# Two message-passing layers on one core: one edge tile in 54 fetched row by row through the queues of SyncE and ScalarE

**Profile.** One profiled execution on the slowest core, in us unless ns is written; L12 is line 12 of the kernel. 1 busy time (PEld: TensorE's weight loads), 2 busy tenths in 40 slices (PEclk: granted clock), 3 DMA queues, 4 the chain that ended last, 5 costly groups with the idle time before them and its releaser, 6 DMA issues.

```text
span 3885.3 us, 121831 instructions
## 1 busy us (share of the span) xinstructions
PE 3593.0 (92%) x41545; PEld 3180.9 (82%) x41545; DVE 2433.5 (63%) x6163; ACT 509.8 (13%) x1191; POOL 2912.2 (75%) x3079
## 2 busy tenths in 40 slices
PE   7888889899999999999799999999999999999998
PEld 6888778888888888888687777777788888888887
DVE  6656556556666666666465566655566666666665
ACT  2000000001111111111111111111122221222122
POOL 7777777777777777777677777777777777777776
PEclk9999999999999999999899999999999999999999
DMA  6555555555555555555333333333333333333333
GB/s 169 141 136 141 136 140 140 140 137 150 151 149 152 147 149 148 153 147 149 86 78 78 79 78 78 79 78 78 79 84 87 85 85 87 85 85 85 86 85 75
DMA packets 508924, 436.28 MB, mean 112 GB/s; under 512 B 163464, under 2 KB 459378, under 8 KB 508626
## 3 DMA queue, kind: packets, MB, share of 16 engines
q0 software_dynamic: 147360, 251.69, 26.6%
q10 hardware_dynamic: 185546, 112.77, 10.6%
q1 hardware_dynamic: 175935, 70.68, 7.7%
HBM read 410.72 MB, written 24.06 MB: 112 GB/s over the span
## 4 chain that ended last, share of the span: by engine, by line
POOL 40%; issue 25%; PE 22%; DMA 7%; SPq 2%; DVE 2%; ACTq 1%; DVEq 1%; POOLq 1%; ACT 1%
POOL work L268 40%; PE psum_all L1075 10%; PE psum_all L323 5%; PE psum_all L327 4%; DMA work<-in_x,idx 3%; PE psum_all L457 2%; DMA work<-y_dram,idx 1%; DMA work<-in_src 1%; SPq L760 1%; DMA idx<-in_src 1%; DVEq L192 1%; DMA work<-in_x 1%; DVE work L282 0%; PE psum_all L476 0%; ACT work L416 0%
## 5 line engine op out<-in xcount | busy, mean ns | idle before, releaser
L268 POOL DMA_INDIRECT work<-y_dram,idx x1563 | 1482.7, 949 | 495.1 <-issue 445.0
L268 POOL DMA_INDIRECT work<-in_x,idx x1507 | 1428.5, 948 | 459.5 <-issue 431.6
L323 PE MATMUL psum_all<-work 128*128 128x128 f32 x6252 | 939.8, 287 | 224.0 <-DVE work L313 98.1
L323 PEld LDWEIGHTS psum_all<-work 128*128 128x128 f32 x6252 | 807.4, 194 | 380.0 <-DVE work L313 167.5
L1075 PE MATMUL psum_all<-work 128*128 128x160 f32 x5488 | 872.6, 309 | 0.2
L1075 PEld LDWEIGHTS psum_all<-work 128*128 128x128 f32 x5488 | 774.3, 192 | 19.7 <-issue 2.9
L309 DVE TENSOR_TENSOR work<-psum_all,work 128x384 f32<-128x384 f32 x521 | 290.7, 558 | 639.0 <-DMA work<-y_dram,idx 635.2
L1148 PE MATMUL psum_all<-fc,work 100*128 100x192 f32 x3126 | 650.5, 345 | 0.0
L1148 PEld LDWEIGHTS psum_all<-fc,work 100*128 100x128 f32 x3126 | 496.2, 190 | 90.9 <-issue 90.9
L1301 DVE TENSOR_TENSOR work<-work,psum_all 128x768 f32<-128x768 f32 (+1 forms) x476 | 437.5, 919 | 164.5 <-PE psum_all L1075 152.3
L1008 ACT ACTIVATE work<-psum_all 100x384 f32<-100x384 f32 x521 | 255.1, 490 | 1322.3 <-PE psum_all L1125 1302.4
(11 more groups left out here) (107 smaller groups left out, 1365.9 us busy)
## 6 DMA issues: line engine op xcount, KB each, us to landing
work<-in_x ACTq DMA_DIRECT2D x448, 240.0 KB
work<-y_dram,idx POOLq DMA_INDIRECT x1563
work<-in_x,idx POOLq DMA_INDIRECT x1507
rad_dram<-work SPq DMA_DIRECT2D x261, 45.0 KB
work<-rad_dram SPq DMA_DIRECT2D x521, 22.5 KB
work<-rad_dram SPq DMA_DIRECT2D x521, 15.0 KB
work<-rad_dram SPq DMA_DIRECT2D x521, 7.5 KB
work<-in_radial SPq DMA_DIRECT2D x87, 90.0 KB
```

The costliest lines, as they stand in the source:

```text
L268: pool.indirect_dma_start(gat[q][:, k, :], None, table, bass.IndirectOffsetOnAxis(idx[h][:, t:t + 1], 0)).then_inc(landed[q], 16)
L323: pe.matmul(bank[0].rearrange("p (j n) -> p j n", j=4), rows[:, k, 0:P], hots[:, k, 1:5, :], start=(k == 0), stop=(k == K - 1))
```

**Old kernel.**

| what | value |
| --- | --- |
| timed executions, median (lowest to highest) | 3899.14 us (3889.41 to 3901.19) |
| the profiled execution's own time, and its span | 3887.15 us, 3885.3 us |
| TensorE busy | 92% of the span |
| GpSimd (POOL) busy | 75% |
| VectorE busy | 63% |
| ScalarE busy | 13% |
| chain that ended last, by engine | POOL 40%, issue 25%, PE 22%, DMA 7% |
| share of 16 DMA engines in the slices of layer 0, of layer 1 | 0.5 to 0.6, 0.3 |

**Reference program.**

```python
# layer 0: rows of x
ss, vv = s[src], v[src]
out0 = C0 * (ss * e0 @ W1 + dot * INV3 @ W2)
out1 = C1 * (p3 + p4 + p5)
m_agg = segment_sum(concat(out0, out1), dst, n)
x = layernorm(x + layer0)
# layer 1: rows of y = linear(x), weights w from a two-layer radial network
h = relu(edge_length_embedded @ W_fc1 / sqrt(10)) * sqrt(2)
w = h @ W_fc2 / sqrt(100)
y0, y1 = l0[edge_src], l1[edge_src]
m0, m1, m2, m3 = ...      # w times y times edge attributes
s0..s3 = segment_sum(m0..m3, edge_dst, N)
x = layernorm(x + layer1)
```

**Patch.** In each of the 13 early runs of both layers, the third tile of the run's last block is no longer gathered by GpSimd. SyncE and ScalarE fetch 64 of its 128 rows each, every row by a DMA of its own (640 bytes), in slots of 12 or 16 rows (SyncE, layer 0) and 8 rows (ScalarE, and SyncE in layer 1). The row numbers of a slot come into registers by one load, from a small buffer that a DMA fills once in a run. So an early run has 51 gathers in layer 0 (52 before) and 53 in layer 1 (54 before); late runs have 52 and 54 as before. The last block of such a run is put into a seventh buffer, `gat_run`, in the late runs too. In layer 1 the three radial DMAs of a block become one, which reads the 30 rows of a block three times and writes 90 rows of `rad` (60 before), and `fc1` has 90 rows to match. In layer 0 SyncE's radial stores and loads stand at another place in its order, and VectorE makes the four split steps in the last two blocks of an iteration. In layer 1 all engines' loops are unrolled over runs of three iterations.

```diff
...
 GROUPS = [range(lo, min(lo + 3, NT)) for lo in range(0, NT, 3)]
 PICK_HALF = 2 * RUN - 1
+BY_SP, BY_ACT = range(2)
+ROWS = (64, 64)
+EARLY_RUNS = (EARLY - 1) // RUN
+LEFT_OUT = ((K, PICKED), (1, 0))
+
+
+def slots(*counts):
+
+    at, lo = {}, 0
+    for n, point, rows in counts:
+        at[n, point] = (lo, rows)
+        lo += rows
+    return at
+
+
+SLOTS = (
+    (slots((0, 0, 12), (0, 1, 12), (1, 0, 12), (1, 1, 12), (2, 0, 16)),
+     slots(*((n, q, 8) for n in range(RUN) for q in (0, 2, 4) if n < 2 or q < 4))),
+    (slots(*((n, q, 8) for n in range(RUN) for q in (0, 2, 4) if n < 2 or q < 4)),
+     slots(*((n, q, 8) for n in range(RUN) for q in (0, 2, 4) if n < 2 or q < 4))),
+)
...
-        rad = [carve(BE // 2, 6 * NB).bitcast(BF16) for _ in range(U)]
+        rad = [carve(BE // 2, 9 * NB).bitcast(BF16) for _ in range(U)]
+        gat_run = by_edge_tile(D)
+        used[0] = -(-used[0] // 8) * 8
+        row_idx = [carve(n, 1).bitcast(I32) for n in ROWS]
 
         pick_rows = [work[:, shared0 + 480 + 480 * n:shared0 + 960 + 480 * n].rearrange("p (r d) -> p r d", d=D) for n in range(3)]
         pick_hot = [work[:, prod0 + 768 * n:prod0 + 768 * n + 768].rearrange("p (r e) -> p r e", r=3) for n in range(2)]
         pick_diag = work[:, prod0 + 1536:prod0 + 1792].rearrange("p (k e) -> p k e", k=PICKED)
...
         def iterations(engine, body, ending, found=None, before_flags=lambda: None, run=1):
 
-            def chunks(b, lo, tile):
+            def chunks(b, lo, tile, by_row=False):
                 for n in range(run):
-                    body(lo + n, False, False, None if tile is None else tile + n, (n, b) if run > 1 else None)
+                    body(lo + n, False, False, None if tile is None else tile + n, (n, b, by_row) if run > 1 else None)
 
             runs, late_runs = (EARLY - 1) // run, (ITERS - 1 - EARLY) // run
             assert (EARLY - 1) % run == 0
             body(0, True, False, None, None)
             with engine.Fori(0, runs) as b:
-                chunks(b, b * run + 1, None)
+                chunks(b, b * run + 1, None, True)
             before_flags()
...
             g = group_of(pick, q)
             return [] if g is None else [g, g + 1] if g == len(GROUPS) - 2 else [g]
 
-        def landed_by(i, s, pick):
-
-            if s < U - 1 or pick == ():
+        def gat_of(pick, q):
+
+            return gat_run if picking(pick, q) else gat[q]
+
+        def landed_by(layer, i, s, pick):
+
+            soon, late = LEFT_OUT[layer]
+            if s < U - 1:
                 return i * (16 * K) + 16 * K
             if pick is None:
-                return (i + 1) * 16 * K - i // RUN * 16 * PICKED
-            n, b = pick
-            return b * (16 * (RUN * K - PICKED)) + (16 * K * (n + 2) - 16 * PICKED * (n == RUN - 1))
-
-        def refill_indices(sp, i, h, loaded, landed, pick):
+                return (i + 1) * 16 * K - (EARLY_RUNS * 16 * soon + (i // RUN - EARLY_RUNS) * 16 * late if i else 0)
+            n, b, by_row = pick
+            if by_row:
+                return b * (16 * (RUN * K - soon)) + (16 * K * (n + 2) - 16 * soon * (n == RUN - 1))
+            return b * (16 * (RUN * K - late)) + (16 * K * (n + 2) - 16 * late * (n == RUN - 1) - EARLY_RUNS * 16 * (soon - late))
+
+        def refill_indices(sp, layer, i, h, pick):
 
             for s in range(3 * h, 3 * h + 3):
-                wait_apart(sp, landed[s], landed_by(i, s, pick))
-            sp.dma_start(idx[h][:], a["src"][bass.ds(i * 2 + (2 + h), 1)].rearrange("o p t -> (o p) t")).then_inc(loaded[h], 16)
-
-        def gather_block(pool, i, q, first, table, loaded, landed, freed, skipped=0):
+                wait_apart(sp, gathered[layer][s], landed_by(layer, i, s, pick))
+            sp.dma_start(idx[h][:], a["src"][bass.ds(i * 2 + (2 + h), 1)].rearrange("o p t -> (o p) t")).then_inc(idx_loaded[layer][h], 16)
+
+        def row_numbers(engine, by, layer, i, pick):
+
+            if not pick[2]:
+                return
+            lo = (0, ROWS[BY_SP])[by]
+            engine.dma_start(row_idx[by], a["src"][bass.ds(i * 2 + PICK_HALF, 1), lo:lo + ROWS[by], H - 1:H].rearrange("o p t -> o (p t)"),
+                             allow_slow_non_contiguous=True)\
+                  .then_inc(row_idx_loaded[layer][by], 16)
+
+        def fetch_rows(engine, by, layer, i, pick, point, table, freed):
+
+            lo, n = SLOTS[layer][by].get((pick[0], point), (0, 0)) if pick is not None and pick[2] else (0, 0)
+            if n and lo == 0:
+                wait_apart(engine, row_idx_loaded[layer][by], pick[1] * 16 + 16)
+                wait_apart(engine, freed, i * U)
+            if n:
+                _, rows = nc.values_load_multi_w_load_instructions(
+                    row_idx[by][0:1, lo:lo + n], engines=[(SP, ACTIVATION)[by]], min_val=0, max_val=N - 1,
+                    skip_runtime_bounds_check_because="an edge's source is a node")
+                for e, row in enumerate(rows, (0, ROWS[BY_SP])[by] + lo):
+                    engine.dma_start(gat_run[e:e + 1, K - 1, :], table[bass.ds(row, 1), :]).then_inc(rows_landed[layer][by], 16)
+
+        def wait_rows(engine, layer, pick):
+
+            for by in (BY_SP, BY_ACT) if pick[2] else ():
+                wait_apart(engine, rows_landed[layer][by], pick[1] * (16 * ROWS[by]) + 16 * ROWS[by])
+
+        def gather_block(pool, i, q, first, table, loaded, landed, freed, pick, tiles=range(K)):
             h = q // 3
             if q % 3 == 0:
                 wait_apart(pool, loaded[h], i * 16 + 16)
             if not first:
 
                 wait_apart(pool, freed, i * U + (q + 1 - U))
-            for k in range(skipped, K):
+            for k in tiles:
                 t = q % 3 * K + k
-                pool.indirect_dma_start(gat[q][:, k, :], None, table, bass.IndirectOffsetOnAxis(idx[h][:, t:t + 1], 0)).then_inc(landed[q], 16)
+                pool.indirect_dma_start(gat_of(pick, q)[:, k, :], None, table, bass.IndirectOffsetOnAxis(idx[h][:, t:t + 1], 0)).then_inc(landed[q], 16)
 
         def attr(t):
 
...
         def load_radial(sp, dst, c, semaphore):
 
-            for lo, n in ((0, 3), (3, 2), (5, 1)):
-                sp.dma_start(dst[lo * NB:(lo + n) * NB, :], rad_dram[bass.ds(c, 1), 0:n].rearrange("o m b e -> (o m b) e"))\
-                  .then_inc(semaphore, 16)
+            sp.dma_start(dst,
+                         rad_dram[bass.ds(c, 1), :].rearrange("o m b e -> o (m b) e").to_broadcast([3, 3 * NB, BE])).then_inc(semaphore, 16)
 
         def weighted_rows(dve, z, w, y):
 
...
                     if pick is not None and pick[0] == 0:
                         sp.dma_start(pick_idx, a["src"][bass.ds(i * 2 + PICK_HALF, 1)].rearrange("o p t -> (o p) t")[:, 2 * K:2 * K + PICKED])\
                           .then_inc(pick_idx_loaded, 16)
+                        row_numbers(sp, BY_SP, 0, i, pick)
                     if not last:
-                        refill_indices(sp, i, 0, idx_loaded[0], gathered[0], pick)
+                        refill_indices(sp, 0, i, 0, pick)
+                    if tile is not None:
+                        nodes0.load(sp, tile, a["x"])
+                    if not first:
+                        radial_out(i - 1)
+                        radial_in(i)
+                    if not last:
+                        fetch_rows(sp, BY_SP, 0, i, pick, 0, a["x"], summed[0])
                     else:
                         sp.wait_ge(pick_done, PICK_CREDIT + RUNS * len(GROUPS))
                         for n, t in enumerate(LAST):
                     if first:
                         sp.dma_start(rel[:, SOON:].bitcast(I32), a["dst_tiles"][:, SOON:]).then_inc(rel_rest_loaded, 16)
                         sp.dma_start(sh[:, SOON:], a["sh"][:, SOON:]).then_inc(sh_rest_loaded, 16)
-                    if tile is not None:
-                        if not early(tile, 1):
-                            nodes0.store(sp, tile - 1)
-                        nodes0.load(sp, tile, a["x"])
                     if not last:
-                        refill_indices(sp, i, 1, idx_loaded[0], gathered[0], pick)
-                    radial_out(i)
+                        refill_indices(sp, 0, i, 1, pick)
+                    if tile is not None and not early(tile, 1):
+                        nodes0.store(sp, tile - 1)
                     if not last:
-                        radial_in(i + 1)
+                        fetch_rows(sp, BY_SP, 0, i, pick, 1, a["x"], summed[0])
+                    else:
+                        radial_out(i)
                     if last and tile is not None:
                         nodes0.store(sp, tile)
                 def ending():
                     for s in range(U):
-                        sp.wait_ge(gathered[0][s], landed_by(ITERS - 1 - (s >= LASTQ), s, None))
+                        sp.wait_ge(gathered[0][s], landed_by(0, ITERS - 1 - (s >= LASTQ), s, None))
```

(86 more changed lines are left out.)

**Estimate beforehand.** The prediction took GpSimd's gather queue to bound both layers where the change acts: 3899 - 32.5 us for 26 gathers + 4 us of small delays = 3870 us, 8 times in 10 between 3850 and 3902 us.

**After the run.** New time over old: 0.9959, so close to no change.

| | median | lowest to highest | ratio to before |
| --- | --- | --- | --- |
| before, timed beside it | 3900.16 us | 3889.41 to 3902.63 | |
| changed | 3882.51 us | 3880.57 to 3885.60 | 0.9959 (0.9946 to 0.9971) |

The change makes the kernel 0.41% faster, about 16 us, clear of noise. The forecast was 3870 us, 29 us won by its sum.

What follows compares the result with a forecast made beforehand.

Steps and rivals of the forecast that it cites:

- GpSimd's queue sets the pace in both layers: Where the change acts, GpSimd starts one gather each 1.25 us, idling before it nearly all for issue; TensorE can follow 1.9%.
- 26 gathers x 1.25 us = 32.5 us, less 4 us of small delays: One gather fewer in 13 runs of each layer takes 32.5 us off the path; small delays take back 4 us.
- Row slots fit on SyncE's and ScalarE's queues: A slot of 8 rows takes about 4.4 us, 64 rows some 35 us of a run of about 67 us, either queue.
- The fear of 0.78 us for each issue: Slots of 7.6 us make relus late for TensorE in layer 1: about 3960 us; slower by over 0.3% had chance 0.13.
- ScalarE's later relu is hidden, and SyncE saves two radial issues in each block: In layer 1 a slot delays the next relu about 1.2 us, hidden by its one-block lead; SyncE issues two radial DMAs fewer.
- Longer loop bodies and the wide radial load fit into 4 us of small delays: Delays around slots, fuller DMA engines and longer loop bodies cost 4 us together; radial loads counted only as two issues saved.

**Why the prediction was right in its mechanism and nearly half of the gain was lost.**

The main cause of the outcome: 26 gathers of GpSimd are gone from the path, worth 28 us net, and 12 us of that are lost again, because the edits that come along lead more gathers of layer 1 into a VectorE operation that holds them up. The kernel got 0.41% faster (3900.16 to 3882.51 us; 0.29 to 0.54%), inside the range of 3850 to 3902 us; the forecast of the likeliest case was 3870 us. The loss of 12 us was not among the forecast's terms; the range was wide enough to hold it.

- **GpSimd's queue sets the pace in both layers: right.** The idle time ahead of a gather is 305 ns before and after, nearly all issue, in every stretch. Where it is put down to TensorE, it is no longer than 0.4 us, so GpSimd never waited long for the engines that use its rows, even where these became uneven.
- **26 gathers x 1.25 us = 32.5 us, less 4 us of small delays: right for this part of the change.** The changed kernel without its row DMAs, GpSimd gathering all, took 3905.73 us (ratio 1.0031 to the kernel before). With them it has 0.9959: 0.72%, 28 us. With the hold-ups all but taken away in both (by an edit of VectorE's product, below), the changed kernel took 3854.49 us and the one before 3882.89 us: 28.4 us.
- **Row slots fit on SyncE's and ScalarE's queues: right, at about the price reckoned.** A slot of 8 rows was put at 4.4 us; in layer 1 it lasts 4.37 us on SyncE and 4.05 us on ScalarE (median, from the start of the register load to the end of the last DMA). Its parts differ: a row takes 0.37 to 0.41 us of its queue, a register load of 8 numbers 0.73 us on ScalarE (1.4 us was taken from VectorE's loads). The fear of 0.78 us for each issue did not come true. (That case was put at 3960 us; its own terms, 156 us less a third, give 3870 + 104 = 3974 us.) Here are the register loads and ScalarE's issue (min/median/max ns), in the changed kernel:

```profile
L307 ACTq TENSOR_LOAD <-work x208: 564/727/1316, 43.5 to 2784.8; - x104
L307 SPq TENSOR_LOAD <-work x169: 688/962/1732, 44.4 to 2787.2; - x169
...
L311 ACTq DMA_DIRECT2D work<-y_dram x832: 217/218/782, 1923.4 to 2788.6; - x167
```

- **ScalarE's later relu is hidden, and SyncE saves two radial issues in each block: right for the relu, too rosy for SyncE.** In the first half of layer 1 TensorE never waited for ScalarE, but 60 times for radial rows from SyncE's queue (77.0 us, up to 3.2 us at once). Without the row DMAs there are no such waits. They cost no time that shows, since GpSimd sets the pace.
- **Longer loop bodies and the wide radial load fit into 4 us of small delays: this step failed.** The forecast put the loop bodies, fuller DMA engines and delays around slots at 4 us together, and named the radial load only for the two issues that it saves. The loops and the load, with the other edits that come along, cost 12 us (0.31%, 0.19 to 0.42%). Either alone costs about as much: the unrolled loops of layer 1 put into the kernel before made it 0.26% slower (0.16 to 0.36%), the wide radial load 0.39% (0.25 to 0.54%).
- **How they cost it.** The prediction looked at what each engine's queue has room for, and not at what VectorE's operations do to GpSimd's while they run. In layer 1 VectorE multiplies the one-hots of a block with its edge attributes, 0.56 us, and reads both inputs from SBUF. When a gather starts while this product runs, the gather lasts longer by what is left of the product, less about 0.13 us: 1.30 us instead of 0.95 with 0.48 us left. In the kernel before VectorE waited for the gathers' rows in most blocks (513 of its 521, 636 us in all; 356 in the changed kernel) and so ran in a fixed place of their cadence. In the half without node work 86% of the products started 600 to 800 ns behind a gather's start, where they end ahead of the next one or just behind its start; in the changed kernel 27% do. In the kernel before only 37 gathers of layer 1 were over 990 ns, leaving out its first and last iteration. With the unrolled loops alone the first product of an iteration with node work slides from 246 to 1119 ns (median); with the wide load alone the time between products spreads by 771 ns (107 before). In the changed kernel 112 gathers are over 990 ns, 22 us above the median (5 before, so 16 more; the timed runs say 12).
- **What shows the cause.** With the plain one-hots in PSUM, so that the product has one input in SBUF, VectorE's rhythm stayed as uneven, but 28 long gathers were left, none of them in a product, and the kernel took 3854.49 us, 0.9899 of the kernel before against 0.9959 without that edit. The sum closes: the same edit wins 23 us in the changed kernel and 10 us in the kernel before, so the hold-ups took 13 us more in the changed kernel, next to the 12 us measured with its row DMAs left out.

Here is who waited for the gathers of layer 1 (us in total, times): VectorE's product of the gathered rows, in the kernel before and then in the changed one.

```profile
  DVE work L309: 636.4, 513
...
  DVE work L367: 488.8, 356
```

The Trainium skill says on its page "SBUF — State Buffer", section "Who interferes with whom", that "a DVE instruction with two SBUF inputs contends with a GpSimd instruction that reads SBUF", and that one with at most one SBUF input, outside the two-port modes, does not; it says that `tensor_tensor`, the product's operation, has no such mode. DVE is VectorE. The trace agrees on both counts (1.30 us beside the product from `work` and `sh`, 0.95 us beside the same product from PSUM). The same section infers that a `tensor_tensor` leaves the making of DMA descriptors alone, since that writes; for the indirect gathers here the measurement says otherwise at their start, up to 0.39 us each. A gather also reads its row numbers from `idx` in SBUF, which would put it under the first rule; which of its steps is held is not shown.

Why the wide load makes VectorE uneven stays open. TensorE waits for radial rows in the early half of layer 1 of the changed kernel (2000 to 2700 us; in total, times, longest):

```profile
PE psum_all L1206 <- DMA work<-rad_dram: 62.7, 47, 3.2
```

But this wait comes with the row DMAs on SyncE's queue and not with the wide load: with the three narrow loads in its place it is still 53.4 us in 43 waits, and without the row DMAs there is none, though VectorE is uneven all the same. The row DMAs may move VectorE too: beside the narrow loads 90 gathers of the early half are over 990 ns, and 11 in the kernel before with the unrolled loops alone.

The edit in the kernel before won 10 us, twice its 5 us above the median gather. The two traces lie only 4.1 us apart (spans of 3885.3 and 3881.2 us), and the profiled execution of the kernel before, 3887.15 us, is faster than all but one of its 36 timed ones on record. So a usual execution of it may hold more long gathers than the one in the trace; no trace shows that.

**What to carry to other kernels.**

Where GpSimd's indirect DMAs set the pace, look at the spread of their durations and not at their count alone, and at which VectorE operations run when one starts: an operation with both inputs in SBUF holds it up nearly until its end, so the long ones cost most. Put one of the inputs in PSUM where a bank has room; here that one edit was worth 0.6% in the changed kernel, where the change itself won 0.41%. And an edit that only moves an engine off the path (an unrolled loop, fewer and wider DMAs) can still cost time by where it moves that engine's operations: time such edits apart from the one that removes work.

**What the runs showed of the hardware.**

- A gather lasts 946 ns (median; 949 ns in the changed kernel's trace) when it meets no VectorE operation with two inputs in SBUF, and up to 1.34 us in layer 1 when it starts while one runs. It is lengthened by what is left of the operation, less 0.13 us (509 meetings with the product, 111 with the comparison, 45 with an operation of the layer norm). A product of 0.56 us added up to 0.39 us, a comparison of 0.25 us at most 0.09 us. With one of the product's inputs in PSUM nothing is added.
- Once a gather runs, a product that starts leaves it as it is. If the two start together (the product from 45 ns ahead to 26 ns behind), it is the product that is lengthened, from 559 to as much as 634 ns.
- 128 rows fetched by one DMA each, half on either queue, cost each queue 0.37 to 0.41 us a row and did not lengthen a gather of layer 0 (its early half has 0.8 us above the median, 1.2 before), where the DMA engines are busy 0.57 of the time.
- From 2000 to 2500 us, in early layer 1, the granted clock of TensorE was 0.94 of full speed in the changed kernel and 1.00 before, while its busy time fell from 470.8 to 446.4 us. GpSimd waited for it no longer than 0.3 us at a time there, so it is not seen to cost time.
